# Weight splits of the last phase gathered in one group, and the row statistics and roots moved inside the group, in an eight-core four-layer graph kernel

## The edit

`new_weights(i)` names the weights that body i splits. Before, phase 5's first three weights (5,0), (5,1), (5,2) were split by ScalarE at the ends of bodies 16, 17 and 18, and by VectorE inside bodies 17, 18 and 19; the fourth, (5,3), by ScalarE in body 19 and VectorE in body 20. After, ScalarE splits all three at the end of body 15, VectorE writes the first low part at the end of body 15 and the other two together in body 16 ahead of the context variance; (5,3) is split by ScalarE in body 18 and by VectorE in body 19. Bodies 17, 18 and 20 have no low part to write. The statistics of groups 20 and 21 move from the end of bodies 17 and 18 to the place ahead of the context variance, those of group 22 in body 19 from behind `split_h` to the place ahead of the context's gathering. On GpSimd the root of those rows goes ahead of the graph's root and the affine part. In body 20 two pairs of neighbouring steps swap on VectorE and one norm moves ahead on ScalarE.

```diff
         def new_weights(i):
-            n = i // NG + 1
-            if n < len(PHASES) and i % NG < min(3, len(PHASES[n]["mats"])):
-                return n, i % NG
-            if n < len(PHASES) and i % NG == 3 and len(PHASES[n]["mats"]) > 3:
-                return n, 3
-            return None
+            if i // NG + 1 >= len(PHASES) - 1:
+                return {15: ((5, 0), (5, 1), (5, 2)), 18: ((5, 3),)}.get(i, ())
+            return ((i // NG + 1, i % NG),) if i % NG < 3 else {15: ((5, 0), (5, 1), (5, 2))}.get(i, ())
...
# GpSimd, gcn
                 c_attend(F)
+                if ahead(g):
+                    norm_root(g + 3)
                 c_sigma(g)
                 affine(g)
-                if ahead(g):
-                    norm_root(g + 3)
# GpSimd, to_att
                 if g.kind == "gnn":
                     norm_root(X)
+                if ahead(g):
+                    norm_root(g + 3)
                 (n_sigma if g.kind == "gnn" else c_sigma)(g)
                 affine(g)
-                if ahead(g):
-                    norm_root(g + 3)
...
# ScalarE, split_w_hi: the same steps, for every weight of the body
+                for n, m in new_weights(i):
+                    k = w_first(n) + m
+                    act.wait_ge(*raw_in(k))
+                    if n < 5:
+                        act.wait_ge(*low_set(k - 1))
+                    act.wait_ge(*phase_end("projected", n if m == 3 else n - 1))
+                    nc.scalar.activation(w_hi[:, w_slot(n, m)], w_raw[:, k % NRAW], ACT.Identity).then_inc(w_hi_set, 1)
# ScalarE, first_att3
                 a_keep(F, 0, 1)
+                normed(X, 0, 1)
                 a_exps(g, 1)
                 a_keep(F, 2, 3)
-                normed(X, 0, 1)
...
# VectorE, first_att3
+                shift_of(X)
                 a_sums(g, 1)
-                shift_of(X)
                 add_x(g + -1)
                 split_h(F, 0, 1, 2)
                 a_keep_o(g, 0)
-                split_w_lo(g.i - 1)
                 a_nat(F, 0)
...
                 a_top(F, 0)
+                a_add_x(g, 0)
                 a_biased(F, 1)
-                a_add_x(g, 0)
# VectorE, gcn
                 c_nat(F, 2)
-                if g.second:
-                    split_w_lo(g.i - 1)
+                if g.i == 16:
+                    split_w_lo(15, 1, 2)
+                if ahead(g):
+                    stats_of(g + 3)
                 c_variance(g)
...
                 if g.second:
                     add_x(g, 0)
-                    if ahead(g):
-                        stats_of(g + 3)
+                elif g.i == 15:
+                    split_w_lo(15, 0)
                 else:
                     split_w_lo(g.i)
# VectorE, to_att
                     add_x(g + -1, 1)
                     shift_of(X)
+                    stats_of(g + 3)
                     c_gather(g, 0)
...
                 split_h(F, 0, 1, 2)
-                if ahead(g):
-                    stats_of(g + 3)
```

More of the change, by code:

```diff
@@ L1343, in first_low, with split_w_lo @@
                                         ALU.subtract).then_inc(first_lo, 1)
[L1345 to L1353, removed]
+            def split_w_lo(i, *which):
+                for n, m in [new_weights(i)[w] for w in which] if which else new_weights(i):
+                    k = w_first(n) + m
+                    dve.wait_ge(*high_set(k))
+                    nc.vector.tensor_tensor(w_lo[:, w_slot(n, m)], w_raw[:, k % NRAW],
+                                            w_hi[:, w_slot(n, m)].bitcast(F32), ALU.subtract).then_inc(w_lo_set, 1)
             def add_x(g, *ts):
```

## The program it belongs to

```python
h = jnp.maximum(_layernorm(x, axis=-1), 0.0)
x = x + _L0_gnn_ref(h, adj, ...)   # 2 steps: sided scores, exp, mix, norm
h = jnp.maximum(_layernorm(x, axis=-1), 0.0)
x = x + _L1_gnn_ref(h, adj, ...)   # 12 heads of masked attention
h = jnp.maximum(_layernorm(x, axis=-1), 0.0)
x = x + _L2_gnn_ref(h, adj, ...)   # 2 steps: softmax(h h^T) * adj, three
                                   # projections, ctx normed over features, relu
h = jnp.maximum(_layernorm(x, axis=-1), 0.0)
x = x + _L3_gnn_ref(h, adj, ...)   # 12 heads with adj as bias, o @ Wo.T + bo
```

## The kernel as it stood

| what | value |
|---|---|
| median of 3 runs | 373.64 us (373.36 to 391.32) |
| the profiled execution's own time | 372.73 us |
| its span, slowest core (the others 370.2 to 370.9) | 370.9 us |
| TensorE matmul busy | 359.0 us, 97% |
| VectorE busy | 271.3 us, 73% |
| ScalarE busy | 177.9 us, 48% |
| GpSimd busy | 128.4 us, 35% |
| granted TensorE clock, all cores | 1.000 |

### Its profile

How to read it: one execution, slowest core, us unless ns; L and a number is a source line. 1 busy time by engine, 2 the same in 40 slices (tenths; PEclk the granted TensorE clock), 3 DMA queues, 4 the chain that set the end, 5 groups by cost and what they waited for, 6 DMA issues and landing times.

```text
span 370.9 us, 9507 instructions; the slowest of 8 cores (370.2 to 370.9 us)
## 1 busy us (share of the span) xinstructions
PE 359.0 (97%) x3738; PEld 322.0 (87%) x3738; DVE 271.3 (73%) x693; ACT 177.9 (48%) x420; POOL 128.4 (35%) x154
## 2 busy tenths in 40 slices
PE   8999999999999999999999999999989998899996
PEld 8889898998988899998888888988968987889985
DVE  4964643527776879787887877767999898969493
ACT  3545736544764282664634336326533626261452
POOL 3121221045553534143620200105255465353740
PEclk9999999999999999999999999999999999999999
DMA  7998402200110200202100220200200000101002
GB/s 190 251 187 255 164 1 65 65 1 3 64 39 26 68 3 2 65 2 65 36 32 2 65 65 0 65 2 1 65 0 3 3 0 3 44 2 45 2 2 87
DMA packets 9404, 18.90 MB, mean 51 GB/s; under 512 B 1936, under 2 KB 6544, under 8 KB 9360
## 3 DMA queue, kind: packets, MB, share of 16 engines
q1 hardware_dynamic: 9072, 18.04, 17.4%
q10 hardware_dynamic: 288, 0.26, 0.2%
HBM read 16.72 MB, written 1.57 MB: 49 GB/s over the span
## 4 chain that ended last, share of the span: by engine, by line
PE 41%; DVE 10%; issue 7%; POOL 4%; ACT 4%; POOLq 0%; DVEq 0%; ACTq 0%
PE psum L667 17%; PE psum L664 8%; PE psum L736 2%; PE psum L774 2%; DVE s_sb L1452 2%; PE psum L721 2%; PE psum L829 2%; DVE v_x L1421 2%; PE psum L748 1%; PE psum L627 1%; POOL y L486 1%; PE psum L812 1%; PE psum L757 1%; POOL y L484 1%; DVE y L1548 1%
## 5 line engine op out<-in xcount | busy, mean ns | idle before, releaser
L667 PE MATMUL psum<-w_hi,h_hi 128*128 128x384 f32 x240 | 85.8, 359 | 2.2 <-DVE turned_or_lin L1540 1.4
L664 PE MATMUL psum<-h_hi,w_hi 128*128 128x256 f32 x288 | 83.9, 292 | 2.0 <-DVE x_all L1529 0.7
L664 PE MATMUL psum<-h_lo,w_hi 128*128 128x256 f32 x288 | 80.8, 283 | 0.0
L664 PE MATMUL psum<-h_hi,w_lo 128*128 128x256 f32 x288 | 80.7, 282 | 0.0
L667 PE MATMUL psum<-w_lo,h_hi 128*128 128x384 f32 x240 | 80.4, 336 | 0.0
L667 PE MATMUL psum<-w_hi,h_lo 128*128 128x384 f32 x240 | 80.1, 335 | 0.0
L664 PEld LDWEIGHTS psum<-h_hi,w_hi 128*128 128x128 f32 x288 | 54.8, 190 | 9.9 <-issue 6.3
L664 PEld LDWEIGHTS psum<-h_lo,w_hi 128*128 128x128 f32 x288 | 54.7, 191 | 0.1
L664 PEld LDWEIGHTS psum<-h_hi,w_lo 128*128 128x128 f32 x288 | 54.7, 191 | 0.1
L667 PEld LDWEIGHTS psum<-w_hi,h_hi 128*128 128x128 f32 x240 | 44.9, 188 | 10.4 <-issue 4.5
L667 PEld LDWEIGHTS psum<-w_hi,h_lo 128*128 128x128 f32 x240 | 45.1, 188 | 0.1
(11 more groups left out here) (141 smaller groups left out, 701.8 us busy)
## 6 DMA issues: line engine op xcount, KB each, us to landing
w_raw<-w_all SPq DMA_DIRECT2D x16, 576.0 KB, 4.1
rows_all<-v_all SPq DMA_DIRECT2D x15, 192.0 KB, 7.2
w_raw<-w_all SPq DMA_DIRECT2D x9, 192.0 KB, 7.7
out<-x_all SPq DMA_DIRECT2D x8, 192.0 KB, 2.0
x_all<-x_in SPq DMA_DIRECT2D x3, 384.0 KB, 9.9
adjq<-adjs SPq DMA_DIRECT2D x1, 256.0 KB, 6.0
adjt<-adjs SPq DMA_DIRECT2D x1, 256.0 KB, 7.9
adj_n<-adjs SPq DMA_DIRECT2D x1, 256.0 KB, 6.4
```

Of the source, the lines that this page charges most:

```text
L664: mm = nc.tensor.matmul(dst, w[:, s_, c, o * P:(o + 1) * P], h[:, c, 0:GT], start=(k == 0), stop=(k == 3 * C - 1))
L667: mm = nc.tensor.matmul(dst, h[:, c, row:row + P], w[:, s_, c], start=(k == 0), stop=(k == 3 * C - 1) and F.i < LAST)
```

## Expected

TensorE, busy 97% of the span, was taken as the bound. Gains of 1.3 + 0.6 + 0.8 = 2.7 us less a 0.4 us charge gave net 2.3 us: 371.3 us, 8 times in 10 between 369.8 and 373.3 us.

## Measured

The edit cost 0.99% of the run time.

The changed kernel takes 377.13 us (median, 376.86 to 377.21) against 373.61 us for the kernel before in the same series; the ratio is 1.0099, 95% interval 1.0086 to 1.0111. It is slower by 3.5 us, where 2.3 us less had been forecast.

What follows compares the result with a forecast made beforehand.

Steps and rivals of the forecast that it cites:

- the low part of 1.35 us: VectorE, body 20 at 312.61 us: this low part of a weight goes; no gain of its own, within the 0.8 us counted.
- two low parts as a block in body 16: VectorE, body 16: 2.7 us ahead of kept row, kept weights and context; about 2 us of gaps, so TensorE loses 0.4 us.
- statistics of group 20 off the end of body 17: VectorE: moved to where a 1.35 us low part disappears; returns 1.3 of TensorE's 1.4 us wait in body 18.
- the last two together: Bodies 19 to 21: 0.6 us from `v_x` plus 0.8 us from `x_all` and smaller waits, a gain of 1.4 us.
- The three high parts of the weights on ScalarE: Body 15, ScalarE: the three high parts fit in its idle 6.23 us, with no charge to TensorE.
- The 0.6 us wait for `v_x`: Last phase: VectorE enters about 1.5 us earlier as body 19's statistics move, which should remove TensorE's 0.6 us wait.
- The 0.7 us wait for `x_all` in body 21: Bodies 20 and 21: of this TensorE wait and smaller ones, 0.8 us was counted as gain.
- The strongest way to the other side: Bodies 16, 17 stall TensorE 2 us or more, context root late, last phase returns 1 us: about 374.8 us; no chance given.

## Afterwards

### Why the prediction was wrong, and where it was right

The forecast was 371.3 us, 2.3 us faster than before; the kernel took 377.13 us, 3.5 us slower. The main cause is one step that the prediction did not price at all: in body 20, the first of the last phase, ScalarE norms the rows of group 22 ahead of the exponentials and of the next keys and queries that it has to take out of TensorE's banks, while VectorE makes the shift which that norm needs only behind three reductions of 0.95 us each. ScalarE stood idle for 4.41 us in front of the norm, the kept tiles came at 308.59 us into the span where they had come at 305.84 us, and TensorE waited 3.9 us for a bank, 0.5 us before. With this one step moved back the kernel took 371.91 us against 372.95 us (ratio 0.9971), and with this pair of steps alone, the norm and the shift of body 20, put into the kernel before it took 377.63 us (ratio 1.0126). With the norm left in its new place but the shift made one body earlier it took 371.81 us: not the norm's 1.3 us, but the late shift behind which it was put, made the loss.

The prediction read body 20 as a body that only loses work, the low part of 1.35 us. The swap was in the diff, and the timeline of before had what was needed: the kept tiles at 305.84 us, and the shift at 307.80 us behind a reduction that starts at 306.47 us. Even with the shift moved ahead of that reduction, as the change does, it could not be made before some 306.5 us; behind it come the norm (1.31 us) and the exponentials (0.85 us), so that the kept tiles had to come some 2.7 us late. That is my estimate from these rows; they came 2.75 us later in the span.

The clock adds to it. With TensorE idle, the granted clock went from 1.00 to 0.50, from 2.4 to 1.2 GHz, and matmuls of 384 columns took 0.52 us instead of 0.33 us for 5 us after the work had come back. With the wait filled by 24 transposes that do no work, the clock stayed at 0.999 to 1.000 on every core, and the kernel took 375.01 us (ratio 1.0054 instead of 1.0099). The page "TensorE: Matmul & The Clock Gate" of the Trainium skill, section "What's actually happening", says that the array's clock has two states, and falls to 1.2 GHz when TensorE has been idle; by that page, the trace agrees, with 1.00 and 0.50 as its only levels in steady stretches.

The steps of the prediction, in us, by the distances between points that TensorE reaches in every kernel (the scores of body 16, the turning of the next group's rows, the second mix of the probabilities with the values); minus is time won against the kernel before:

| step | forecast | measured |
|---|---|---|
| two low parts as a block in body 16 | +0.4 | +1.00 |
| statistics of group 20 off the end of body 17 | -1.3 | -1.47 |
| from the turned rows of body 18 to those of body 19 | not priced | +0.24 |
| from there to the second mix of body 20, norm moved back | | -1.16 |
| from there to the second mix of body 21, norm moved back | | +0.14 |
| the last two together | -1.4 | -1.02 |
| TensorE's wait for the kept keys | not priced | +3.23 |
| half clock behind it, slowest core | not priced | +2.23 |

The statistics: right in mechanism and nearly in size. TensorE's 1.4 us wait for the kept rows in body 18 is gone, and with the block of low parts cut short, so that nothing is late ahead of it, the same stretch still wins 1.39 us. The weights' split in body 16: the mechanism was right, the size was not. The prediction charged 0.4 us on the ground that VectorE has about 2 us of gaps there. Between the place of the block and the last kept rows of that body the gaps of the kernel before are 0.41, 0.30 and 0.34 us, 1.05 us in all; the gap of 1.10 us behind them comes too late to help. And the block made the work behind it longer: two `h_lo` steps took 0.84 and 1.79 us where they had taken 0.43 and 0.75 us, as they now ran beside GpSimd's work, which began at 255.28 us (that this is why they grew is my reading of the rows). So the last kept rows came 3.1 us late (258.79 us, 255.70 us before), and TensorE fell 1.00 us behind. With the norm moved back and the block cut from 2.62 to 0.27 us besides, the 1.00 us was gone, the `h_lo` steps took 0.43 and 0.75 us again, and the kernel took 370.78 us against 373.19 us (ratio 0.9942). The three high parts of the weights on ScalarE cost nothing, as the prediction said, though not for its reason: they ran from 242.24 to 245.52 us, ahead of the 6.23 us idle stretch that it named, and held the graph's exponentials back by 1.3 us, for which TensorE did not wait.

The 0.6 us wait for `v_x`, which the prediction wanted to remove by bringing VectorE early into the last phase: it went. VectorE was early there and waited 1.06 us for TensorE's first scores, which had themselves a new wait of 0.56 us for `h_lo`. The 0.7 us wait for `x_all` in body 21: it went, but no time came of it. With the norm moved back, TensorE's waits ahead of the turning of the probabilities (with "issue" as releaser) went from 0.5 to 1.1 us, and the stretch to the second mix of body 21 is 18.90 us, before 18.76. Counted from the scores of body 16, TensorE was 1.38 us ahead at its start, but GpSimd's weighing, which precedes this turning, only 1.26 us (80.08 us instead of 81.34 us), so I take the weighing for the next link; no run isolates that, nor the 0.24 us between the turned rows of bodies 18 and 19.

The strongest way to the other side that the prediction named, late kept rows in bodies 16 and 17 together with a late context root, came in part: the block did delay the kept rows, but TensorE lost 1.0 us by it and not 2 us or more, and at the turned rows of body 19 the changed kernel was 0.23 us ahead. Neither this rival nor the forecast held the step that decided. With that step moved back the kernel took 371.91 us, inside the predicted range of 369.8 to 373.3 us, but with about half of the gain: 1.25 us by the distances, where the sum had 2.3 us.

### What to carry to other kernels

On an engine with one list in program order, a step moved ahead costs what its last operand is late by, and it costs this to all steps behind it. So before a move, find in the timeline when each operand is made, and compare that time with the start of the first step that will now stand behind; the busy share of the engine (48% on ScalarE here) says nothing on it. A change of many small moves has to be priced move by move, those on an idle engine too, since it is that engine which frees the busy one's buffers. Of the gaps on an engine, only those between a block of work and the next result that the bounding engine waits for can take it (1.05 of some 2 us here), and the steps that the block pushes on can meet another engine's work and grow.

### What the runs showed of the hardware

The drop of the clock isn't tied to the moment of the wait on every core. On the slowest core it came inside the idle stretch: the clock was 1.00 up to 307.3 us and 0.50 from 308.3 us, and the work came back at 309.27 us. On core 4 of the same execution the clock was still 1.00 as the work came back, and fell about 1 us later, with TensorE fully busy:

```profile
308.30:309.50 1.20, 0.00 (x0) 0.00 (x1) 0.56 (x1) 1.20 (x4) 0.00 (x0) 1.00 0.00 0
309.50:310.50 1.00, 1.00 (x6) 1.00 (x7) 0.93 (x4) 0.49 (x2) 0.06 (x1) 1.00 0.00 0
310.50:311.50 1.00, 1.00 (x6) 0.90 (x5) 1.00 (x2) 0.00 (x0) 1.00 (x1) 0.66 0.07 16
```

The same wait of 3.9 us so cost the cores differently: their spans run from 373.9 to 375.1 us (370.2 to 370.9 us in the kernel before), and the three with a mean clock of 0.991 are the slowest, 374.8 to 375.1 us. As the slowest core makes the time, the kernel pays the worst case among eight.

A VectorE operation of 128x2 elements can be held up by GpSimd. The shift `negb` took 0.15 us in the kernel before, and 0.79 us in the kernel after, from 305.82 to 306.61 us; GpSimd's weighing ran from 305.12 to 306.59 us:

```profile
305.12 1.47 POOL L498 TENSOR_TENSOR turned_or_lin<-turned_or_lin,rinv 128x768 f32<-128x768 f32 x1 [0.71 <-DVE rinv L1494]
```

It ends as GpSimd's operation ends, 0.64 us late, and this is a part of ScalarE's 4.41 us. With the shift made one body earlier it took 0.93 us, from 295.26 to 296.19 us, and again a GpSimd operation ended with it, at 296.16 us:

```profile
295.16 1.00 POOL L480 TENSOR_TENSOR y<-y,rows_all 128x384 f32<-128x384 f32 x1 [1.01 <-ACT y L1082]
295.26 0.93 DVE L1311 SCALAR_TENSOR_TENSOR negb<-mv,rstd 128x2 f32<-128x2 f32 x1
```

In the kernel before, at 307.80 us, it stood between two GpSimd operations (until 307.25 and from 307.96 us). The page "SBUF — State Buffer" of the Trainium skill, section "Who interferes with whom", says that a VectorE instruction with two inputs in SBUF contends with a GpSimd instruction that reads SBUF, as its second input comes through a read port that the two share, and that the lock on it is exclusive; by that page, the trace agrees, as the shift reads `mv` and `rstd`, and the reduction at 304.96, which reads one tile beside the same GpSimd operation, took its usual 0.95 us. No run here takes GpSimd's work away and leaves the shift in its place.
